# Windowed attention before a mixture of experts: head outputs, norms and q's low half move between engines

**Trace summary.** How to read it: one execution, slowest core, us unless ns; L and a number is a source line. 1 busy time by engine, 2 the same in 40 slices (tenths; PEclk the granted TensorE clock), 3 DMA queues, 4 the chain that set the end, 5 groups by cost and what they waited for, 6 DMA issues and landing times. The chain is left out here.

```text
span 1597.3 us, 49206 instructions
## 1 busy us (share of the span) xinstructions
PE 1403.9 (88%) x16250; PEld 1185.2 (74%) x16251; DVE 1095.7 (69%) x2254; ACT 926.4 (58%) x1686; POOL 761.7 (48%) x878
## 2 busy tenths in 40 slices
PE   3888888888888788669799999999999999999996
PEld 1566666666666566559688898888888889888885
DVE  4788888888888888769555555555555555555553
ACT  2566666667676767427455555555555555555553
POOL 2444444444454545227545454544545445454454
PEclk9899999999999999859899999999999999999998
DMA  3344344443444434500383332323233232232322
GB/s 130 100 118 120 114 119 117 118 117 117 117 121 118 117 117 122 150 10 0 134 280 60 48 49 43 51 46 48 46 46 50 46 49 47 45 49 46 49 46 40
DMA packets 94581, 134.16 MB, mean 84 GB/s; under 512 B 11056, under 2 KB 72656, under 8 KB 93456
## 3 DMA queue, kind: packets, MB, share of 16 engines
q1 hardware_dynamic: 67024, 94.86, 19.9%
q0 software_dynamic: 27456, 37.77, 14.7%
HBM read 73.61 MB, written 52.69 MB: 79 GB/s over the span
## 5 line engine op out<-in xcount | busy, mean ns | idle before, releaser
L1299 PE MATMUL pe_h<-xe_T,we_sb 128*128 128x256 f16 x3408 | 420.2, 273 | 12.4 <-issue 10.1
L1313 PE MATMUL pe_y<-we_sb,h_hl 128*128 x3408 | 418.2, 273 | 1.4 <-DVE h_hl L1367 1.4
L1364 DVE TENSOR_TENSOR sq_sb<-r_sb 128x512 f32<-128x512 f32 x284 | 195.9, 690 | 317.9 <-ACT r_sb L1259 310.2
L1299 PEld LDWEIGHTS pe_h<-xe_T,we_sb 128*128 x3408 | 332.5, 98 | 57.2 <-issue 18.0
L1313 PEld LDWEIGHTS pe_y<-we_sb,h_hl 128*128 128x128 f16 x3408 | 332.7, 98 | 40.2 <-issue 1.7
L1207 POOL DMA_INDIRECT rows_in<-xn_rows,idx_st x146 | 147.9, 1013 | 369.7 <-PE pe_x L1280 315.2
L1217 POOL DMA_INDIRECT out_rows<-y_sb,idx_st x142 | 246.2, 1734 | 46.8 <-issue 43.1
L1259 ACT ACTIVATE r_sb<-pe_h 128x512 f32<-128x512 f32 x284 | 167.6, 590 | 162.4 <-PE pe_h L1299 161.3
L1367 DVE TENSOR_TENSOR h_hl<-sq_sb,h_hl 128x512 f16<-128x512 f32 x284 | 196.6, 692 | 23.0 <-ACT h_hl L1263 3.6
L1263 ACT ACTIVATE h_hl<-r_sb 128x512 f16<-128x512 f32 x284 | 179.0, 630 | 21.2 <-ACT r_sb L1259 3.4
L1249 ACT ACTIVATE y_sb<-pe_y,p_st 128x256 f32<-128x256 f32 x142 | 67.2, 473 | 176.3 <-PE pe_y L1313 165.8
(11 more groups left out here) (151 smaller groups left out, 2250.5 us busy)
## 6 DMA issues: line engine op xcount, KB each, us to landing
wp_raw<-in_w SPq DMA_DIRECT2D x64, 256.0 KB, 4.2
w_split<-wp_s SPq DMA_DIRECT2D x64, 256.0 KB, 3.1
we_sb<-w_split SPq DMA_DIRECT2D x8, 2048.0 KB, 8.3
xg<-in_x SPq DMA_DIRECT2D x18, 512.0 KB, 5.9
cg<-in_ctxT SPq DMA_DIRECT2D x18, 512.0 KB, 6.7
out_rows<-x SPq DMA_DIRECT2D x64, 128.0 KB, 2.5
xn_rows<-xn SPq DMA_DIRECT2D x64, 128.0 KB, 1.7
vw<-vw SPq DMA_DIRECT2D x32, 192.0 KB, 2.7
```

The costliest lines, as they stand in the source:

```text
L1299: i = pe.matmul(ps_h[:, c % 2, half * MT:(half + 1) * MT], weights(v, w, ci * F + f * P, P), xT[:, b, a, ci], start=(ci == 0 and w == 0 an ...
L1313: i = pe.matmul(ps_y[:, b, s, 0:D], h_hl[:, c % HR, a, half * MT + s * P:half * MT + (s + 1) * P], weights(v, w, at, D), start=(c == 0 and ...
L1364: dve.tensor_tensor(sq_sb[:, c % 2], r_sb[:, c % 2], r_sb[:, c % 2], ALU.mult).then_inc(sq_done, 1)
```

**Starting point.**

| | before |
|---|---|
| time, median of 3 | 1598.27 us (1597.54 to 1601.68) |
| profiled execution | 1599.14 us, span 1597.3 us |
| TensorE (PE) busy | 1403.9 us, 88% |
| VectorE (DVE) busy | 1095.7 us, 69% |
| ScalarE (ACT) busy | 926.4 us, 58% |
| GpSimd (POOL) busy | 761.7 us, 48% |

**Reference program.**

```python
Q = split_heads(layernorm(x) @ Wq.T + bq)          # 16 heads of width 16
K = split_heads(ctx @ Wk.T + bk); V = split_heads(ctx @ Wv.T + bv)
scores = einsum('bhsd,bhswd->bhsw', Q, windows(K)) / sqrt(16)   # window of 16, causal
attn = softmax(scores, axis=-1)
out = einsum('bhsw,bhswd->bhsd', attn, windows(V))
x = x + tanh(g_xattn) * (merge_heads(out) @ Wo.T + bo)
xf = layernorm(x)                                   # (8192, 256)
logits = xf @ w_g.T                                 # top 2 of 8 experts, capacity 2560
x = x + tanh(g_ffn) * experts(xf, logits)           # square(relu(xf @ c_fc)) @ c_proj
```

**Modification.**

- `take_o`: VectorE took all four 32-row blocks of heads out of `ps_p` and multiplied them by the inverted sums. Now VectorE copies blocks 0 and 1 (`o_low`), ScalarE copies blocks 2 and 3 (`o_high`), and GpSimd multiplies the whole in SBUF (`scale_o`, `o_done`).
- TensorE's `turn_p` waits for `o_low` and `o_high`; `turn_o`, behind it, waits for `o_done`.
- q's low half: VectorE read `ps_g`; now ScalarE keeps a copy of q with its bias in `full` and GpSimd subtracts from it.
- Both norms are applied by VectorE from mean and `rstd` instead of by ScalarE from `shift` and `rstd`; GpSimd no longer makes `mr` and `shift`.

The core of the diff:

```diff
 # GpSimd
+            def scale_o(k, r):
+                pool.wait_ge(rinv_done, cnt(k, r))
+                pool.wait_ge(o_low, cnt(k, r))
+                pool.wait_ge(o_high, cnt(k, r))
+                pool.tensor_tensor(osb[:, :, :], osb[:, :, :], rinv[:, :, :, :].rearrange("p j x h -> p (j x h)").unsqueeze(2).to_broadcast([P, 16, HD]),
+                                   ALU.mult).then_inc(o_done, 1)
 def low_part(k, r, part):
+                if part == 1:
+                    pool.tensor_tensor(q_hl[:, 1], full[:, :, :], q_hl[:, 0], ALU.subtract).then_inc(q_lo, 1)
 def rstd_in(k, r):
-                pool.wait_ge(rstd_done, gcnt(k, r))
-                pool.tensor_tensor(mr[:, :], mv[:, :, 0], rstd[:, :], ALU.mult).then_inc(mr_done, 1)
-                pool.wait_ge(mr_done, gcnt(k, r))
-                pool.tensor_tensor(shift[:, :], zrow[:, 0:GB], mr[:, :], ALU.subtract).then_inc(shift_done, 1)
 def step(k, r):       # the second norm's mr2 and shift2 go in the same way
-                if r % 4 in (0, 3) and has_next(k, r):
+                if r % 4 != 2 and has_next(k, r):
                     low_part(k, r + 4, r % 4)
                 if r % 4 == 1 and ahead(k, r):
                     rstd_in(k, r + 7)
                 if valid(k, r, 0):
+                    scale_o(k, r)
                     low_piece(k, r)
 # ScalarE
 def keep_full(k, r, part):
-                act.activation(full[:, :, :], ps_g[:, :, :], ACT.Copy).then_inc(full_done, 1)
+                if part != 1:
+                    i = act.activation(full[:, :, :], ps_g[:, :, :], ACT.Copy)
+                else:
+                    for c in range(DC):
+                        i = act.activation(full[:, c], ps_g[:, c], ACT.Identity, bias=bq_s[:, c:c + 1])
+                i.then_inc(full_done, 1)
+            def take_o(k, r):
+                act.wait_ge(o_ps, cnt(k, r))
+                if not isint(k) or r >= 1:
+                    act.wait_ge(oT_ps, cnt(k, r - 1))
+                o = ps_p[:, :, :].rearrange("p a (n d) -> p (a n) d", d=64)
+                for v in (2, 3):
+                    rows = slice(32 * v, 32 * v + 32)
+                    i = act.activation(osb[rows], o[rows, :, v * HD:(v + 1) * HD], ACT.Copy)
+                i.then_inc(o_high, 1)
 def step(k, r):       # norm_out and norm2 leave this list
-                if valid(k, r, 2):
-                    norm2(k, r - 2)
                 if r % 4 == 0 and has_next(k, r):
                     ctx_hi(k, r + 4)
                 if valid(k, r, -1):
                     weights(k, r + 1)
                 if has_next(k, r):
                     prep(k, r + 4, r % 4)
-                    if r % 4 == 3 and ahead(k, r):
-                        norm_out(k, r + 5)
+                if valid(k, r, 0):
+                    take_o(k, r)
                 if valid(k, r, 0):
                     high_piece(k, r)
 # TensorE
 def turn_p(k, r):
-                    pe.wait_ge(o_done, cnt(k, r - 1))
+                    pe.wait_ge(o_low, cnt(k, r - 1))
+                    pe.wait_ge(o_high, cnt(k, r - 1))
 def step(k, r):
                 if valid(k, r, 1):
-                    pe.wait_ge(o_done, cnt(k, r - 1))
                     if valid(k, r, 2):
                         pe.wait_ge(oT_done, cnt(k, r - 2))
                 if valid(k, r, 0):
                     turn_p(k, r)
                 if valid(k, r, 1):
+                    pe.wait_ge(o_done, cnt(k, r - 1))
+                    pe.sem_inc(pe_turn, 1)
                     turn_o(k, r - 1)
 # VectorE
+            def norm_out(k, r, batches):
+                    i = dve.tensor_scalar(xn[:, b], xg[:, g, b], mv[:, b, 0:1], rstd[:, b:b + 1], ALU.subtract, ALU.mult)
+            def norm2(k, r):
+                dve.wait_ge(rstd2_done, cnt(k, r))
...
+                dve.tensor_scalar(xn2[:, b], x1[:, b], mv2[:, 0:1], rstd2[:, 0:1], ALU.subtract, ALU.mult).then_inc(xn2_done, 1)
 def take_o(k, r):
-                dve.wait_ge(rinv_done, cnt(k, r))
-                for v in range(V4):
-                    i = dve.tensor_tensor(osb[rows], o[rows, :, v * HD:(v + 1) * HD], rinv[rows]..., ALU.mult)
-                i.then_inc(o_done, 1)
+                for v in (0, 1):
+                    i = dve.tensor_copy(osb[rows], o[rows, :, v * HD:(v + 1) * HD])
+                i.then_inc(o_low, 1)
 def step(k, r):
                 if valid(k, r, 0):
-                    low_p(k, r)
+                    low_p(k, r, (0, 1))
+                if valid(k, r, 2):
+                    norm2(k, r - 2)
+                if valid(k, r, 0):
                     invert_sums(k, r)
...
-                if r % 4 == 1 and has_next(k, r):
-                    low_q(k, r + 4)
...
+                if r % 4 == 2 and ahead(k, r):
+                    norm_out(k, r + 6, (0, 1))
+                if r % 4 == 3 and ahead(k, r):
+                    norm_out(k, r + 5, (2, 3))
```

More of the change, by code:

```diff
@@ L164, in build_kernel @@
         zrow = sa("zrow", [P, D])
-        mr, shift = sa("mr", [P, GB]), sa("shift", [P, GB])
-        mr2, shift2 = sa("mr2", [P, 1]), sa("shift2", [P, 1])
         wp_raw = sa("wp_raw", [P, 2, PIECE])
@@ L186, in build_kernel @@
         pT_ps, pT_hi, pT_lo, rinv_done = sem("pT_ps"), sem("pT_hi"), sem("pT_lo"), sem("rinv_done")
-        o_ps, o_done, oT_ps, oT_done = sem("o_ps"), sem("o_done"), sem("oT_ps"), sem("oT_done")
+        pe_turn = sem("pe_turn")
+        o_low, o_high, o_done = sem("o_low"), sem("o_high"), sem("o_done")
+        o_ps, oT_ps, oT_done = sem("o_ps"), sem("oT_ps"), sem("oT_done")
         y_ps, x1_done, st2_done, xn2_done = sem("y_ps"), sem("x1_done"), sem("st2_done"), sem("xn2_done")
@@ L195, in build_kernel @@
         rstd_done, rstd2_done = sem("rstd_done"), sem("rstd2_done")
-        mr_done, mr2_done = sem("mr_done"), sem("mr2_done")
-        shift_done, shift2_done = sem("shift_done"), sem("shift2_done")
         wp_in = [sem(f"wp_in{i}") for i in range(2)]
@@ L349, in low_part @@
                 g = (r // 4) % 2
-                pool.wait_ge(full_done, gcnt(k, r, 2) - (1 if part == 0 else 0))
+                pool.wait_ge(full_done, gcnt(k, r, 3) - 2 + (0, 1, None, 2)[part])
                 if part == 0:
                     pool.tensor_tensor(xT_hl[:, 1], full[:, :, :], xT_hl[:, 0], ALU.subtract).then_inc(xT_lo, 1)
+                if part == 1:
+                    pool.tensor_tensor(q_hl[:, 1], full[:, :, :], q_hl[:, 0], ALU.subtract).then_inc(q_lo, 1)
                 if part == 3:
@@ L355, in low_part, with low_piece @@
                                        ALU.subtract).then_inc(v_lo, 1)
+            def scale_o(k, r):
[4 more added lines that the diff above has]
+                                   ALU.mult).then_inc(o_done, 1)
+            def low_piece(k, r):
+                b = r % 2
+                pool.wait_ge(wp_hi, cnt(k, r))
+                if not isint(k) or r >= 2:
+                    pool.wait_ge(wp_out[b], 16 * (4 * k + r // 2))
+                pool.tensor_tensor(wp_s[:, b, 1], wp_raw[:, b], wp_s[:, b, 0], ALU.subtract).then_inc(wp_done, 1)
             def rstd_in(k, r):
@@ L363, in rstd_in, with rstd_2 @@
                 pool.tensor_tensor(rstd[:, :], var_e[:, :], mhalf[:, 0:GB], ALU.pow).then_inc(rstd_done, 1)
-                pool.wait_ge(rstd_done, gcnt(k, r))
-                pool.tensor_tensor(mr[:, :], mv[:, :, 0], rstd[:, :], ALU.mult).then_inc(mr_done, 1)
-                pool.wait_ge(mr_done, gcnt(k, r))
-                pool.tensor_tensor(shift[:, :], zrow[:, 0:GB], mr[:, :], ALU.subtract).then_inc(shift_done, 1)
-            def low_piece(k, r):
-                b = r % 2
-                pool.wait_ge(wp_hi, cnt(k, r))
-                if not isint(k) or r >= 2:
-                    pool.wait_ge(wp_out[b], 16 * (4 * k + r // 2))
-                pool.tensor_tensor(wp_s[:, b, 1], wp_raw[:, b], wp_s[:, b, 0], ALU.subtract).then_inc(wp_done, 1)
+            def rstd_2(k, r):
+                pool.wait_ge(st2_done, cnt(k, r, 2))
+                pool.tensor_tensor(var_e2[:, :], mv2[:, 1:2], eps_t[:, 0:1], ALU.add).then_inc(var2_done, 1)
+                pool.wait_ge(var2_done, cnt(k, r))
+                if not isint(k) or r >= 1:
+                    pool.wait_ge(xn2_done, cnt(k, r - 1))
+                pool.tensor_tensor(rstd2[:, :], var_e2[:, :], mhalf[:, 0:1], ALU.pow).then_inc(rstd2_done, 1)
             rstd_in(0, 0)
@@ L380, in _ @@
             split_c(0, 0)
+            low_part(0, 0, 1)
             low_part(0, 0, 3)
@@ L390, in step @@
                 if valid(k, r, 2):
[L391 to L400, removed]
+                    rstd_2(k, r - 2)
                 if has_next(k, r):
@@ L430, in keep_full @@
                 if part > 0:
-                    act.wait_ge(xT_lo, gcnt(k, r))
+                    act.wait_ge(xT_lo if part == 1 else q_lo, gcnt(k, r))
                 elif not isint(k) or r >= 4:
                     act.wait_ge(v_lo, gcnt(k, r - 4))
```

(45 more changed lines are left out.)

**After the run.** Slower: a run takes 8.2% more time than it did.

The changed kernel takes 1728.8 us (median, 1726.8 to 1735.2) against 1599.2 us for the kernel before, measured beside it: a ratio of 1.082, 95% interval 1.078 to 1.085. That is 130 us slower. The forecast was 1642 us, 43 us slower, and at most 1685 us.

The account below looks back on a forecast made before the run. The prediction expected the order of the engines' lists, not busy time, to decide: +2.9, +2.4 and -2.4 us, net +2.9 us per four steps, sixteen times, about +45 us, giving 1642 us, range 1590 to 1685 us.

Parts of the forecast that it names:

- Step 1: VectorE, attention part: fullest engine, 470.9 of 540 us; per four steps about 4.9 us leave, 2 to 3 return.
- Step 2: ScalarE's list: its head copies, behind the exponential and preparation, delay TensorE's turning of weights, +2.9 us per four steps.
- Step 3: GpSimd's list: scaling behind the 2.14 us low part delays turned heads 0.8 us in three steps of four, +2.4 us.
- Step 4: Attention part: VectorE's relief where it ends last, and ScalarE's four norms leaving, about -2.4 us per four steps.

**Why the direction was right and the size three times too small.**

**The main cause.** The change puts longer waits into TensorE's chain of steps, and behind those waits TensorE's clock is at 1.2 GHz, its lower level. Of the 121 us that the loop of the attention part grew, 78 are the same 8388 products taking 586 instead of 509 us (granted clock 0.84 for 0.96), and 43 are more idle time on TensorE. The second part did not move (939 and 940 us). That the clock is a cause and not only a sign was shown by filling two of the waits with products that nothing reads: the changed kernel got 48 us faster, 1728.8 to 1681.1, with more work in it, while the same fillers made the kernel before 8 us slower. What opens the waits is not one thing. Moved alone, the norms cost 5.8% (89 us), the split heads 3.9% (about 63 us) and q's low half 2.5% (38 us), 190 us in all where the whole change costs 130. Put back alone in the changed kernel, the heads gave 20 us and the norms none. So the step that failed above all is one that the forecast did not have: it priced TensorE's products at full clock behind the longer waits (step 5).

**Step 1: VectorE is the fullest engine, and the change relieves it. Failed.** The forecast took about 4.9 us off VectorE in four steps and gave back 2 to 3 for the norms. The norms took 6.5 us in four steps, so VectorE got more to do: over the attention loop it is busy 560 us after and 538 before (time in which an operation is held up counts as busy). There are eight norm operations in four steps; one alone took 0.41 us and two in a row 0.72, about 3.1 us for all, if nothing holds them up. But the second norm took 2.42 us when GpSimd ran its 2.35 us sum beside it, ending 0.14 us behind that. It happened in 12 of 45 steps, each time where GpSimd goes on to this sum as soon as it has made the rstd that the norm waits for, so that both start together. With the norms alone moved, letting GpSimd wait until the second norm was written brought the norm's mean from 1.12 to 0.41 us and the kernel from 1690.0 to 1626.7 us. Here the Trainium skill bears on it, page "SBUF — State Buffer", section "Who interferes with whom": VectorE and GpSimd share one pair of ports, which is a lock, and tensor_scalar is among the operations that can enter a mode that takes it; of that mode it says "Whoever issues first gets the shared pair for the whole instruction; the other **fully blocks** (not throttle)". The trace agrees in that GpSimd's operation started first, by 0.07 us, and the norm ended just behind it; that the norm ran in that mode, and that the cause is this lock and no other shared thing, no run here shows.

**Step 2: ScalarE's half of the heads comes late, behind the exponential and two copies. Right in the delay, too large in what it costs.** In the step with q it was put at 3.3 us after the exponential; the trace has 3.1 (306.06 to 309.16), where the kernel before had the heads out after 1.85. The forecast added 2.9 us in four steps for it. TensorE's wait for the heads, ahead of the turned (transposed) weights, grew from 0.60 us a step (32.9 us in 55 steps) to 0.98 (44.2 in 45), 1.5 us in four steps.

**Step 3: GpSimd's scaling stands behind its subtraction for a low half and delays the turned heads by 0.8 us in three steps of four. Right in kind, too small, and no lever.** TensorE waited there for 42.9 us in 33 of 45 steps, 3.8 us in four steps where 2.4 were put down. In the step with q the first norm's rstd, which the forecast did not count, stands ahead of the scaling too, another 1.2 us. With the scaling put ahead of the subtraction the kernel took 1743.6 us, 15 more: GpSimd then stood still for ScalarE's copies, and the second norm's rstd came later (58.8 us of waiting for it, 31.5 before that edit). The wait was in the chain, but removing it by reordering was not free.

**Step 4: the gains, -2.4 us in four steps, from VectorE's relief and ScalarE's lost norms. The size came out, the reason did not.** All idle time of TensorE grew by 3.0 us in four steps (91.6 us in 55 steps, 108.6 in 45, from 60 to 600 us) and the two waits of steps 2 and 3 by 5.3, so its other waits shrank by about 2.3. But VectorE was not relieved, and no part brought a gain by itself. An engine that arrives later, and at a lower clock, would also find more of its inputs ready, which no run separated. That the idle time came out as forecast, 43 us for about 45, is therefore at least in part luck.

**Step 5, which the forecast did not have: TensorE's clock. It is the larger part of the miss.** All terms were taken at durations of TensorE at full clock; the lower clock stood at nothing, and the same products took 78 us more. Beside the 2.19 us wait ahead of the turned heads, twelve products of k took 4.79 us, most of it at a clock of 0.50, where they took 2.76 at 1.00. With q's low half alone moved TensorE was idle hardly longer than before (109 and 106 us), but ahead of the turned normed rows it had twelve waits of about 3.2 us instead of twenty-six of at most 1.5, and its products took 542 instead of 509 us; behind one such wait, of 3.21 us, the clock was at 0.50 for 6 us. The Trainium skill, page "TensorE: Matmul & The Clock Gate", section "HAM oscillation — how this bites in real kernels", tells of a kernel in which each wait for a transfer throttles TensorE, so that the next run of work starts cold, at the lower clock. The trace agrees for the 4.79 us run, though the waits here are for other engines, and not each of them is followed by a fall: in the kernel before the clock stayed at 1.00 behind waits of 1.17 and 1.54 us.

**What stays open.** Why the three losses do not add. With the heads and q's low half moved and the norms left on ScalarE the kernel took 1732.7 us, the whole loss (ratio 1.083), where the two cost 3.9 and 2.5% alone; with the norms and q's low half moved it took 1708.7 us (1.068), where they cost 5.8 and 2.5% alone. So heads and q together cost more than their sum, and the norms on top of them nothing. In the step with q, ScalarE's copy of q stands ahead of its heads and GpSimd's subtraction for q ahead of the scaling, which could tie the two; this was not separated. In the changed kernel, in both with one part put back and with the norms alone moved, the clock from 60 to 600 us is at 0.83 to 0.88, so one set of waits may suffice for the loss of clock. q's low half was not put back alone, the changed kernel was not run with both the fillers and GpSimd held back, and the order of ScalarE's list (heads ahead of the preparation of q, k and v) was not tried.

**What to carry to other kernels.**

Before work is moved off the fullest engine, write down for each moved piece what its new engine's list puts ahead of it and which engine waits for it; a busy share says nothing on that. Before an operation goes to VectorE, look at what GpSimd starts at the same moment, above all where the end of one GpSimd operation lets both start. And when waits on TensorE grow, price its next run of products at half clock too: in this kernel that was more than the waits themselves.

**What the runs showed of the hardware that was not expected.**

- A 128x256 tensor_scalar on VectorE, from SBUF to SBUF, took 0.41 us alone and 2.42 us beside GpSimd's 2.35 us tensor_tensor. The head copies out of PSUM kept their 0.41 us (0.40 to 0.42 in all 90, four pairs of them for 0.3 to 0.6 us beside a 2.13 us tensor_tensor of GpSimd).
- The granted clock can fall with hardly more idle time: 109 us of it, with twelve waits of about 3.2 us among them, went with a clock of 0.90 over the attention loop, and 106 us, mostly in shorter waits, with 0.96.
- 496 extra products in the waits raised the clock from 0.84 to 0.98 and made the changed kernel 48 us faster; in the kernel before they cost 8 us.
